# Attention of two image pairs: emission order written out step by step, with a semaphore for each image side

### Which function is being tuned?

```python
x = L0_conv(x)                                   # group norm, attention over positions
x = x + L1_conv(_gn(x))                          # squeeze, 1x1 and 3x3 convolutions
t = _to_tokens(x)                                # [4, 256, 128]
t = t + L2_attn(_ln_t(t), Wq, Wk, Wv, Wo)        # a = 0: 8 heads of 16, window of 64 keys, causal
t = t + L2_ffn(_ln_t(t), weight, bias)           # y = x @ (sign(w - mean) * mean|w|) + b;
                                                 # round(clip(y, -1, 1) * 7) / 7
t = t + L3_attn(_ln_t(t), W_K, W_Q, W_V, W_O)    # a = 1: 8 heads of 16, causal
t = t + L3_ffn(_ln_t(t), W_router, W1, b1, W2, b2)  # 8 experts of 512, the best two per token
# attention, per image and head:
#   softmax(mask(q @ k.T) / sqrt(16)) @ v, heads joined, @ Wo.T
```

### What was edited?

The loops over stretches and units are replaced on every engine by a written list of calls. Semaphores that were shared by all images become two, one for each image side (`n % 2`), so that the two images of a pair may go in either order. The projection is split into keys and queries, each with waits of its own, which lets them stand inside the stretch before. What an engine does is the same in number and shape; which engine does which copy of probabilities is the same too.

Helpers (the diff cut to its core):

```diff
+LANES = 2
-        aqk_full, k_hi_ready, q_hi_ready, k_parts_ready, q_lo_ready, atv_full = (
-            sem(n) for n in ("aqk_full", "k_hi_ready", "q_hi_ready", "k_parts_ready", "q_lo_ready", "atv_full"))
+        ak_full, aq_full, k_hi_ready, q_hi_ready, k_parts_ready, q_lo_ready, atv_full = (
+            sems(n, LANES) for n in (
+                "ak_full", "aq_full", "k_hi_ready", "q_hi_ready", "k_parts_ready", "q_lo_ready", "atv_full"))
...
+        def passed(a, n):
+            return a * (B // LANES) + n // LANES
+        def earlier(a, n):
+            return (a, n - LANES) if n >= LANES else (a - 1, n + LANES)
+        def later(a, n):
+            return (a, n + LANES) if n < LANES else (a + 1, n - LANES)
...
-            def project(a, n):
-                pe.wait_ge(lnT_ready, normed(2 * a, n))
-                for dst, w in ((lane[n][1], A_WK[a]), (lane[n][0], A_WQ[a])):
-                    for g in range(2):
-                        last = mm(dst[:, g * T:(g + 1) * T], w[:, g * 128:(g + 1) * 128], hT[n][:, :],
-                                  start=True, stop=True)
-                    last.then_inc(aqk_full, 1)
+            def project_keys(a, n):
+                pe.wait_ge(lnT_ready[n % 2], normed(2 * a, n))
+                if passed(a, n):
+                    b, m = earlier(a, n)
+                    pe.wait_ge(exp_done[m], (b + 1) * UNITS)
+                for g in range(2):
+                    last = mm(lane[n][1][:, g * T:(g + 1) * T], A_WK[a][:, g * 128:(g + 1) * 128], hT[n][:, :],
+                              start=True, stop=True)
+                last.then_inc(ak_full[n % 2], 1)
+            def project_queries(a, n):
+                pe.wait_ge(lnT_ready[n % 2], normed(2 * a, n))
+                if passed(a, n):
+                    b, m = earlier(a, n)
+                    pe.wait_ge(exp_done[m], b * UNITS + UNITS - 1)
+                for g in range(2):
+                    last = mm(lane[n][0][:, g * T:(g + 1) * T], A_WQ[a][:, g * 128:(g + 1) * 128], hT[n][:, :],
+                              start=True, stop=True)
+                last.then_inc(aq_full[n % 2], 1)
...
+            def copy_probs(a, n, u):
+                dve.wait_ge(pT_full[n], a * UNITS + u + 1)
+                if u >= 2:
+                    dve.wait_ge(mixed[n % 2], passed(a, n) * UNITS + u - 1)
+                V.tensor_copy(probT[n][:, u % 2, :], lane[n][2][:, :]).then_inc(pT_ready[n], 1)
+            def quantized_variance(n):
+                dve.wait_ge(x3_ready[n % 2], n // 2 + 1)
+                norm_variance([n])
```

TensorE, from the first projection to the scores of the second stretch; then the end of the second stretch:

```diff
-            for n in PAIRS[0]:
-                project(0, n)
-            for p, (a, ns) in enumerate(PHASES):
...
-                for u in range(1, UNITS + 1):
-                    unit_step(a, ns, u, ASIDE[p], PHASES[p - 1][0] if p else None)
-                if p < len(PHASES) - 1:
-                    following = PHASES[p + 1]
-                    if p >= 1:
-                        for n in following[1]:
-                            turn(2, n)
-                    for n in following[1]:
-                        project(following[0], n)
-                unit_step(a, ns, UNITS + 1, ASIDE[p])
+            project_keys(0, 0)
+            project_keys(0, 1)
+            project_queries(0, 1)
+            project_queries(0, 0)
+            values(0, 0)
+            values(0, 1)
+            scores(0, 1, 0)
+            scores(0, 1, 1)
+            scores(0, 0, 0)
+            scores(0, 0, 1)
...
+            scores(0, 0, 5)
+            turn_probs(0, 0, 3)
+            project_queries(0, 3)
+            turn_probs(0, 1, 4)
+            turn_probs(0, 0, 4)
+            mix(0, PAIRS[0], 3)
+            project_keys(0, 2)
+            turn_probs(0, 0, 5)
+            turn_probs(0, 1, 5)
+            project_keys(0, 3)
+            turn_inverse_sums(0, 0)
+            project_queries(0, 2)
+            turn_inverse_sums(0, 1)
+            mix(0, PAIRS[0], 4)
+            mix(0, PAIRS[0], 5)
+            values(0, 2)
+            values(0, 3)
+            scores(0, 2, 0)
+            scores(0, 3, 0)
...
+            turn_probs(0, 2, 4)
+            turn(2, 0)
+            mix(0, PAIRS[1], 3)
+            turn_probs(0, 3, 4)
+            turn(2, 1)
+            turn_probs(0, 2, 5)
+            project_keys(1, 0)
+            turn_probs(0, 3, 5)
+            turn_inverse_sums(0, 2)
+            project_keys(1, 1)
+            turn_inverse_sums(0, 3)
+            project_queries(1, 1)
+            project_queries(1, 0)
+            mix(0, PAIRS[1], 4)
+            mix(0, PAIRS[1], 5)
```

VectorE, the start of the first stretch, the first hand-over, the second hand-over, and the end of the last stretch:

```diff
-                lower_keys(a, ns[0])
-                masked_keys(a, ns[0], 0)
-                lower_queries(a, ns[0])
-                lower_keys(a, ns[1])
-                masked_keys(a, ns[0], 1)
-                lower_queries(a, ns[1])
-                if p == 0:
-                    for n in PAIRS[1]:
-                        norm(0, n)
-                for n in ns:
-                    copy_values(a, n)
-                    largest(a, n, 0)
-                if p:
-                    for n in ns:
-                        normalize(PHASES[p - 1][0], other(n))
-                units(a, ns, ASIDE[p], PHASES[p - 1][0] if p else None)
+            lower_keys(0, 0)
+            lower_keys(0, 1)
+            masked_keys(0, 0, 0)
+            masked_keys(0, 0, 1)
+            lower_queries(0, 1)
+            copy_values(0, 1)
+            copy_values(0, 0)
+            lower_queries(0, 0)
+            largest(0, 1, 0)
+            largest(0, 1, 1)
+            norm(0, 2)
+            norm(0, 3)
...
+            copy_probs(0, 1, 4)
+            copy_probs(0, 0, 4)
+            lower_queries(0, 3)
+            inverse_sums(0, 1)
+            inverse_sums(0, 0)
+            lower_keys(0, 2)
+            masked_keys(0, 2, 0)
+            masked_keys(0, 2, 1)
+            lower_keys(0, 3)
+            lower_queries(0, 2)
+            normalize(0, 0)
+            copy_values(0, 3)
+            copy_values(0, 2)
+            largest(0, 2, 0)
+            largest(0, 3, 0)
...
+            quantized_variance(0)
+            largest(0, 3, 5)
+            quantized_variance(1)
+            norm(2, 0)
+            norm(2, 1)
+            copy_probs(0, 2, 4)
+            inverse_sums(0, 2)
+            copy_probs(0, 3, 4)
+            inverse_sums(0, 3)
+            lower_keys(1, 0)
+            masked_keys(1, 0, 0)
+            masked_keys(1, 0, 1)
+            lower_keys(1, 1)
+            lower_queries(1, 1)
+            lower_queries(1, 0)
+            normalize(0, 2)
+            copy_values(1, 0)
+            copy_values(1, 1)
+            normalize(0, 3)
+            largest(1, 1, 0)
+            largest(1, 0, 0)
...
+            copy_probs(1, 2, 4)
+            copy_probs(1, 3, 4)
+            gates(0)
```

More of the change, by code:

```diff
@@ L444, in _ @@
                 zero_unseen(n)
-            for n in range(B):
-                power(0, n)
-            for p, (a, ns) in enumerate(PHASES):
-                for n in ns:
-                    masked_keys(a, n)
-                if p == 0:
[L451 to L470, removed]
+            power(0, 0)
@@ new lines, in _ @@
+            power(3, 1)
+            power(3, 0)
+            after_norm(3, 0)
+            after_norm(3, 1)
+            split_weights(4, 2)
+            for n in PAIRS[0]:
+                lower_tokens(n)
+            split_weights(4, 3)
+            split_weights(5, 0)
+            split_weights(5, 1)
+            split_weights(5, 2)
+            split_weights(5, 3)
+            split_weights(6, 0)
+            split_weights(6, 1)
+            split_weights(6, 2)
+            split_weights(6, 3)
@@ L539, in exp_of_gap @@
                 nc.scalar.activation(gap[:, of], gap[:, of], ACT.Exp).then_inc(exp_gap, 1)
[L541 to L544, removed]
-                    for n in ns:
[L546 to L555, removed]
             def inverse_sums_turned(a, n):
-                act.wait_ge(rT_full, a * B + n + 1)
-                copy(rT[n % 2][:, :], lane[n][2][:, 0:T]).then_inc(rT_ready, 1)
+                act.wait_ge(rT_full[n % 2], passed(a, n) + 1)
+                copy(rT[n % 2][:, :], lane[n][2][:, 0:T]).then_inc(rT_ready[n % 2], 1)
             def first_queries_keys(n):
@@ L628, in _ @@
                 turned(0, n)
[L629 to L636, removed]
[L637 to L642 removed]
+            upper_keys(0, 0)
@@ new lines, in _ @@
+            upper_keys(0, 1)
+            upper_queries(0, 1)
+            masked_keys(0, 1, 0)
+            masked_keys(0, 1, 1)
+            upper_queries(0, 0)
+            exps(0, 1, 0)
+            exps(0, 1, 1)
+            exps(0, 0, 0)
+            exps(0, 1, 2)
+            exps(0, 0, 1)
+            turned(0, 3)
+            turned(0, 2)
+            exps(0, 0, 2)
+            probs_turned(0, 1, 1)
+            probs_turned(0, 0, 1)
+            exps(0, 1, 3)
+            exps(0, 0, 3)
@@ new lines, in _ @@
+            exps(0, 2, 0)
```

(218 more changed lines are left out.)

480 lines of the change are left out of this document (295 added, 185 removed).

### What did one profiled run look like?

The page is one execution under the profiler, slowest core; times in us unless marked ns, Lnnn a source line. Parts: engine busy times, 40 slices in busy tenths (PEclk is TensorE's granted clock), DMA queues, the critical chain, the costliest instruction groups (busy, mean ns, idle before and its releaser), DMA issues.

```text
span 247.2 us, 4532 instructions
## 1 busy us (share of the span) xinstructions
PE 230.5 (93%) x1491; PEld 172.9 (70%) x1493; DVE 200.3 (81%) x524; ACT 172.7 (70%) x500; POOL 88.0 (36%) x155
## 2 busy tenths in 40 slices
PE   7999998899988989799897998999999999999993
PEld 2698666467765758466575666788888888888882
DVE  3677899966596897968799674889999996699885
ACT  2386455799698967998679976965855666666550
POOL 5200225988898556286288450002300000000000
PEclk9999999999999999999999999999999999999999
DMA  6910000004430300002000000510220002612001
GB/s 182 359 30 4 0 1 0 0 10 133 117 85 5 85 3 0 0 3 86 3 0 1 3 0 7 170 42 0 55 77 0 3 0 55 202 42 76 12 1 42
DMA packets 9318, 11.71 MB, mean 47 GB/s; under 512 B 704, under 2 KB 5952, under 8 KB 9168
## 3 DMA queue, kind: packets, MB, share of 16 engines
q1 hardware_dynamic: 8864, 11.09, 14.7%
q10 hardware_dynamic: 432, 0.33, 0.4%
HBM read 10.87 MB, written 0.56 MB: 46 GB/s over the span
## 4 chain that ended last, share of the span: by engine, by line
PE 62%; DVE 24%; ACT 8%; issue 2%; DMA 1%; POOL 1%; DVEq 0%; SPq 0%
PE bank L1006 6%; PE bank L1018 6%; PE bank L1007 6%; PE bank L1008 6%; PE bank L1019 6%; PE bank L1021 6%; DVE negmax L1146 5%; ACT early_prob L525 5%; PE bank L770 4%; PE bank L746 3%; PE bank L786 3%; DVE kM L1132 2%; DVE k_parts L1116 2%; DVE q_lo L1122 2%; PE bank L832 2%
## 5 line engine op out<-in xcount | busy, mean ns | idle before, releaser
L656 ACT ACTIVATE hb<-bank,pk 128x512 f32<-128x512 f32 x64 | 42.9, 706 | 20.6 <-PE bank L1008 20.6
L1401 DVE TENSOR_TENSOR hlo<-hb,hhi 128x512 fp32r<-128x512 f32 x64 | 43.1, 696 | 8.1 <-ACT hhi L659 7.0
L1146 DVE TENSOR_REDUCE negmax<-bank 128x2 f32<-128x384 f32 (+2 forms) x48 | 30.4, 641 | 13.0 <-PE bank L752 12.9
L525 ACT ACTIVATE prob<-bank,negmax 128x192 f32<-128x192 f32 (+1 forms) x64 | 28.2, 454 | 3.9 <-DVE negmax L1146 3.5
L486 ACT ACTIVATE probT<-bank 128x512 f32<-128x512 f32 x38 | 22.7, 610 | 4.3 <-PE bank L770 2.9
L1006 PE MATMUL bank<-xhi,w_hi 128*128 128x512 f32 x64 | 25.3, 396 | 0.0
L375 POOL TENSOR_TENSOR rstd<-ve,neghalf 128x2 f32<-128x2 f32 x16 | 11.4, 724 | 38.7 <-DVE ve L1103 38.7
L1018 PE MATMUL bank<-hhi,w_hi 128*128 128x512 f32 x64 | 25.1, 392 | 0.0
L1008 PE MATMUL bank<-xhi,w_lo 128*128 128x512 f32 x64 | 25.0, 390 | 0.0
L1007 PE MATMUL bank<-xlo,w_hi 128*128 128x512 f32 x64 | 25.0, 390 | 0.0
L1019 PE MATMUL bank<-hhi,w_lo 128*128 128x512 f32 x64 | 24.9, 389 | 0.0
(11 more groups left out here) (154 smaller groups left out, 516.8 us busy)
## 6 DMA issues: line engine op xcount, KB each, us to landing
w_raw<-w SPq DMA_DIRECT2D x16, 256.0 KB, 3.1
comb_b<-routes SPq DMA_DIRECT2D x16, 256.0 KB, 3.4
pk<-packed SPq DMA_DIRECT2D x1, 1280.0 KB, 8.4
pk<-packed SPq DMA_DIRECT2D x1, 560.0 KB, 5.7
xs<-x SPq DMA_DIRECT2D x3, 128.0 KB, 2.7
out<-acc SPq DMA_DIRECT2D x3, 128.0 KB, 1.7
xs<-x ACTq DMA_DIRECT2D x1, 128.0 KB, 2.9
out<-acc ACTq DMA_DIRECT2D x1, 128.0 KB, 1.8
```

The costliest lines, as they stand in the source:

```text
L525: last = nc.scalar.activation(prob_of(n, u)[:, of], lane[n][u % 2][:, of], ACT.Exp, bias=negmax[n][:, unit_query(u), h:h + 1], accum_out=s ...
L656: nc.scalar.activation(hb[blk % 2][:, j, :], h_bank[j][:, :], ACT.Relu, bias=bias).then_inc(h_ready, 1)
L1146: V.tensor_reduce(negmax[n][:, unit_query(u), heads[0]:heads[-1] + 1], lane[n][u % 2][:, :].rearrange("q (h k) -> q h k", h=len(heads))[:, ...
L1401: V.tensor_tensor(hlo[blk % 2][:, j, :], hb[blk % 2][:, j, :], hhi[blk % 2][:, j, :].bitcast(F32), ALU.subtract).then_inc(hlo_ready, 1)
```

### How long did it take before?

| what | value |
|---|---|
| median of three runs | 248.85 us (248.84 to 248.93) |
| the profiled execution, its own time | 249.03 us |
| its span in the trace | 247.2 us |
| granted TensorE clock | 1.00 |
| busy, whole span | PE 93%, PEld 70%, DVE 81%, ACT 70%, POOL 36% |

### What was predicted before the run?

No engine was taken as full; a hand-over chain between pairs over TensorE, ScalarE and VectorE set the end. Gains 2.0 + 1.3 + 1.4 - 0.4 = 4.3 us gave 244.55, predicted as 244.5 us, 241.0 to 248.3 in 8 of 10 cases.

### What happened to the run time?

Run time went down by 3.3%.

The changed kernel takes 240.37 us (median of 6 runs, 240.02 to 241.9) against 248.89 us (median of 6, 248.8 to 249.18): a ratio of 0.9671, 95% interval 0.9639 to 0.9702. The profiled execution took 240.61 us, its span is 238.8 us, the granted clock 0.999.

What follows compares the result with a forecast made beforehand.

Steps and rivals of the forecast that it cites:

- The projections start sooner, so the hand-overs shrink.: At the three hand-overs, projections ahead of the last turned probabilities and mixes: 2.0 us at the first, 1.4 together later.
- its way to the slower side: Three stretches: full VectorE only shifts its queue, ScalarE starts each about 0.6 us later; 250.6 us, slower given 0.11.
- The first hand-over gives 2.0 us: First hand-over: 1.3 of VectorE's 2.39 us idle before its first key step, plus a 0.69 us query step leaving the chain.
- The start of the first stretch gives 1.3 us.: First stretch's start: second pair's norms move behind two maxima, one query step needed first; first maximum 1.3 us earlier.
- The second and third hand-over give 0.7 us each: Second and third hand-over: projections one turning and mix sooner, VectorE idle only 1.05 us before keys; 1.4 us together.
- Nothing inside a stretch changes the time.: Between a stretch's first and last exponential: the forecast sum held no term for the order there.
- The gates wait for the last exponential: 0.4 us.: Very end of the attention stretches: gates now wait for the last exponential, charged as a 0.4 us loss.

### Why was the prediction right on the direction and wrong on the size?

The prediction was 244.5 us, in a range of 241.0 to 248.3; the kernel took 240.37 us, below the range. Faster was right, and the gain was 8.5 us instead of 4.3.

The main cause of the measured gain: in the second and third stretch the chain of side work for the other pair (residual, first norm, turning, product with the quantized weight, quantization, second norm) ends 4.7 and 4.6 us sooner after the stretch's first exponential (17.1 instead of 21.8 us in the second stretch), because its middle stands earlier in the written lists. Of 4.4 us between the second image's residual and its product in the second stretch, 3.0 come from TensorE's list (turning and product with the quantized weight) and 1.4 from VectorE's (the norm in between). The next pair's projections read the second norm, and in the kernel before it was the last thing they waited for: it ended 2.1 us behind the stretch's last exponential. Putting turning, product, bias and quantization back by one unit in these two stretches took the time from 240.37 to 248.43 us. In its profiled execution, which ran at a granted clock of 0.998 and took 247.18 us, the norm and the next stretch's start both came 3.9 us later in the second stretch, though the last exponential came only 1.7 us later. That kernel also made VectorE wait 3.26 us for the product with maxima queued behind, so not all of its cost need be the chain's.

Of the 4.7 us that the norm came sooner the stretch got 2.65, because the other path to the next projections, scores, maxima and exponentials, got shorter by only 2.3 us (19.7 to 17.4 us in the second stretch). In the changed kernel both end within 0.3 us. This is read from the two traces; no run moved one of the paths alone.

- "The projections start sooner, so the hand-overs shrink." Half right. With the early projections alone undone the kernel took 244.51 us, so they are worth 4.1 us, against 2.0 + 1.4 us forecast for all that changes at the hand-overs. But at the hand-overs that need a second norm they paid only on top of the earlier chain. Put alone into the kernel before, each image's keys and queries in one block, they made it 6.2 us slower (255.48 against 249.24 us): TensorE waited 1.44 us for the late norm, the other image's probabilities queued behind the projections, and the granted clock fell to 0.57. That a projection issued early blocks what stands behind it in the queue was not in the prediction; its way to the slower side let the early projection "gain nothing" instead.
- "The first hand-over gives 2.0 us: 1.3 of VectorE's idle time, and 0.69 for a query step that leaves the chain." Mis-sized. From first exponential to first exponential the first stretch shrank by 0.76 us; from its last exponential to the next first one it became 1.08 us shorter (8.25 to 7.17), and 0.32 went back ahead of that. The idle time came nearly as forecast: the first key step follows the last exponential by 1.9 us instead of 3.1. The 0.69 us did not: from that key step to the next first exponential it takes 5.25 us instead of 5.14, as a normalization and the second value copy now stand there in place of the query step.
- "The start of the first stretch gives 1.3 us." It gave 0.89 us. The two norms did move behind the maxima, but the prediction let one query step do for the first maximum, and in the new list both still stand ahead of it, at 43.83 and 45.10 us.
- "The second and third hand-over give 0.7 us each, because VectorE was idle for only 1.05 us before the keys." This is the step that failed. It took the arrival of the norm as fixed and looked for idle time behind it. Each of these two stretches gave 2.65 to 2.73 us: the chain to that norm became 4.7 and 4.6 us shorter, and 2.0 and 1.8 us went back into the part behind the norm, where in the changed kernel two copies of probabilities on VectorE and the last turnings on TensorE now stand (9.4 instead of 7.4 us in the second stretch, and 11.2 without the early projections).
- "Nothing inside a stretch changes the time." This was said by omission: the sum had no term for it, and gave no reason. It failed too. From first to last exponential the second, third and fourth stretch became 2.3, 2.0 and 2.5 us shorter. The fourth, which has no second norm, gave 1.43 us net. Putting back the old opening of the last three stretches alone (both images' units 0 and 1 first, then both residuals) cost 2.3 us, and 0.6 to 0.9 us from first to last exponential in each.
- "The gates wait for the last exponential: 0.4 us." From the last exponential to the turning of the routes it was 1.1 us more than before (3.25 against 2.15 us); the term was mis-sized and is within the fourth stretch's sum.

The place of the wait was read correctly: in the kernel before, the chain that ended last did run over the hand-over, through the second norm (91.57 us), its turning (92.23) and the projections (92.67), and likewise one stretch later. What was missing was to follow the chain back from there, through a product that came 9.5 us after its residual, though the instructions between them are busy for about 3 us.

The orders aren't separable. The old order inside the stretches under the new hand-overs took 255.63 us, more than either whole list, so the single costs above don't add up to 8.5 us and shares of it are not given.

Some of these kernels stalled because VectorE took its list in order: with the side work one unit later, one maximum had its scores done at 78.5 us and ran at 80.69, behind a bias that waited for its product. The Trainium skill, "TensorE: Matmul & The Clock Gate", section "Architectural detail: the array is 16× 32×32, not 1× 128×128", says that "ACT/DVE are strict FIFO". The trace agrees: no maximum passed the 3.26 us wait.

Open: what each path would give alone. The new place of the last variances and norms ahead of the copies wasn't tried by itself; the part of the chain behind the product took 8.9 us before and 9.1 us after, so none of the second stretch's 4.7 us shows there. The old opening wasn't tried together with late projections. GpSimd's splitting of the experts' weights was moved as well, and no run moves it alone.

### What carries over to other kernels?

Where a stage's end waits for a long side chain of another item, measure from the stage's first instruction to the chain's last link, and compare that with the stage's own last instruction. If the chain ends last (here 21.8 us against 19.7), follow it back and look for links that come long after their input is ready; an earlier place for them pays until the other path ends last. Issue the next stage's first products early only when their input is ready by then: in an in-order list an early product that waits holds up finished work behind it. Do not price parts of a written order one by one: of six mixes of the old and the new order three came out slower than the whole of either.

### What did the runs show of the hardware?

TensorE's clock can fall behind a standstill in the middle of the kernel. In the kernel before with the early projections alone, TensorE was busy for 0.56 us of the 2 us from 89 to 91 us; the granted clock was 0.57 from 91 to 93 us and 0.58 from 93 to 95 us, and eight 128x256 products took 3.46 us instead of 1.89. A granted share of 0.50, seen from 88 to 92 us with the old order inside the new hand-overs, is the lower of the two levels, 1.2 GHz, and 1.00 the upper, 2.4 GHz. The Trainium skill, "TensorE: Matmul & The Clock Gate", section "What's actually happening", says that "the default state is throttled, and activity releases the throttle"; the trace agrees, with 1.00 again from 95 to 99 us, after TensorE had been busy all of the time from 93 to 95. A wait at the wrong place on TensorE can thus cost twice, once as idle time and once in the matmuls behind it.

It does not have to. With the side work one unit later TensorE stood still for 2.41 us and was busy for 1.60 of the 4 us from 86 to 90, and the clock of that execution stayed at 1.00 there and up to 96 us:

```profile
86.00:88.00 2.00, 0.33 (x3) 0.09 (x1) 1.58 (x6) 1.52 (x8) 1.75 (x3) 1.00 0.00 0
88.00:90.00 2.00, 1.27 (x21) 0.90 (x22) 1.67 (x6) 0.38 (x1) 0.99 (x2) 1.00 0.00 0
```

The same program took 246.73 to 251.42 us in its ten runs, at granted clocks of 0.999 to 0.978, the slowest at the lowest clock; the kernel before, timed beside it, took 248.72 to 249.64 us.

VectorE's quantization step on 128x256 elements (L1535) took 0.29 us in one trace (side work one unit later, 81.47 us), with GpSimd idle beside it, and 0.77 us in the changed kernel's (76.84 us), where GpSimd was splitting weights during the same time. No run shows that GpSimd is the reason.
